# A tick's first projection ahead of the transposition of the mixed rows

### What does this kernel compute?

```python
def _L0_attn_ref(x, Wq, bq, Wk1, bk1, Wk2, bk2, Wv1, bv1, Wv2, bv2, g1, g2, g3, g4, ln_g, ln_b, Wo, bo):
    ...
    q = proj_heads(Wq, bq)                     # z = x + x @ W.T + b, 16 heads of 16
    k1, k2, v1, v2 = (the same with the other weights)
    S1 = jnp.einsum('bhnd,bhne->bhde', k1, v1) / n
    S2 = jnp.einsum('bhnd,bhne->bhde', k2, v2) / n
    ...
    out = y1 * gr(g1) + y2 * gr(g2) + y3 * gr(g3) + y4 * gr(g4)
    mu = out.mean(axis=-1, keepdims=True)
    var = jnp.mean((out - mu) ** 2, axis=-1, keepdims=True)
    out = (out - mu) * jax.lax.rsqrt(var + LN_EPS) * ln_g + ln_b
    return out @ Wo.T + bo
```

### What does the change do?

`projected(0)` (the tile one tick back) and `turned` (the tile three ticks back) change places in the lists of TensorE, ScalarE and VectorE. No instruction is added or taken away.

```diff
-            ticks(act, [(4, routed), (1, transposed), (3, norm_mixed), (3, mixed), (3, turned), (1, projected(0)), (0, norm),
+            ticks(act, [(4, routed), (1, transposed), (3, norm_mixed), (3, mixed), (1, projected(0)), (3, turned), (0, norm),
...
-                        (3, turned), (1, projected(0)), (4, split_pieces(dve, experts_weights.gate_up_low)),
+                        (1, projected(0)), (3, turned), (4, split_pieces(dve, experts_weights.gate_up_low)),
...
-            ticks(pe, [(4, routed), (1, transposed), (2, squares), (3, turned), (1, projected(0)),
+            ticks(pe, [(4, routed), (1, transposed), (2, squares), (1, projected(0)), (3, turned),
                        (4, logit), (5, position), (3, output), (1, queries), (1, projected(1)),
                        (0, last_norm), (2, mix)], last_norm_end)
```

### Where does the old version spend its time?

The page is one execution under the profiler, slowest core; times in us unless marked ns, Lnnn a source line. Parts: engine busy times, 40 slices in busy tenths (PEclk is TensorE's granted clock), DMA queues, the critical chain, the costliest instruction groups (busy, mean ns, idle before and its releaser), DMA issues. The chain is left out here.

```text
span 1258.7 us, 24405 instructions
## 1 busy us (share of the span) xinstructions
PE 1181.2 (94%) x7917; PEld 1065.2 (85%) x7917; DVE 922.1 (73%) x1652; ACT 832.1 (66%) x1465; POOL 376.9 (30%) x413
## 2 busy tenths in 40 slices
PE   7999999999999999999878999975999999999995
PEld 6989999999999999999767777863889889889885
DVE  1477787777777877777656777764888888888883
ACT  1367787877787788877645454532677777777764
POOL 2000000000000000000011454465186676676675
PEclk9999999999999999999999999976999999999998
DMA  4497999899989985655310111113565576566563
GB/s 171 150 301 227 243 250 245 246 250 244 246 246 247 245 230 175 199 183 175 96 51 1 36 50 42 42 64 109 177 161 162 137 173 158 146 169 168 147 146 36
DMA packets 103989, 205.77 MB, mean 163 GB/s; under 512 B 18665, under 2 KB 45553, under 8 KB 103922
## 3 DMA queue, kind: packets, MB, share of 16 engines
q1 hardware_dynamic: 81010, 166.78, 43.3%
q0 software_dynamic: 22912, 38.17, 15.9%
HBM read 164.93 MB, written 42.12 MB: 164 GB/s over the span
## 5 line engine op out<-in xcount | busy, mean ns | idle before, releaser
L493 DVE TENSOR_TENSOR n_lo<-n_raw,n_hi 112x1024 fp32r<-112x1024 f32 x128 | 156.3, 1221 | 14.9 <-ACT n_hi L368 14.7
L631 PE MATMUL ps_m<-v_hi,w_hi 128*128 128x256 f32 x512 | 150.1, 293 | 4.5 <-DVE w_lo L498 4.5
L498 DVE TENSOR_TENSOR w_lo<-ps_v,w_hi 128x512 fp32r<-128x512 f32 x128 | 87.7, 685 | 89.1 <-ACT w_hi L380 89.1
L1472 POOL DMA_DIRECT2D r_xs<-a_bias_row x40 | 24.5, 612 | 413.0 <-PE ps_s L598 413.0
L631 PE MATMUL ps_m<-v_hi,w_lo 128*128 128x256 f32 x512 | 144.8, 283 | 0.0
L631 PE MATMUL ps_m<-v_lo,w_hi 128*128 128x256 f32 x512 | 144.7, 283 | 0.0
L598 PE MATMUL ps_s<-halves,g_hi 128*128 128x404 f32 x512 | 141.5, 357 | 0.2 <-DVE halves L488 0.2
L1815 POOL DMA_INDIRECT out<-e_y,e_token x64 | 112.7, 1761 | 84.0 <-ACT e_y L1869 66.0
L368 ACT ACTIVATE n_hi<-n_raw 112x1024 fp32r<-112x1024 f32 x128 | 135.1, 1055 | 1.1 <-DMA n_raw<-ctxN 1.1
L488 DVE TENSOR_TENSOR halves<-stage,halves 128x1616 fp32r<-128x1616 f32 x64 | 117.8, 1841 | 14.9 <-ACT halves L361 14.9
L1890 ACT ACTIVATE stage<-e_ps_u,e_gub 128x512 f32<-128x512 f32 (+1 forms) x96 | 59.3, 618 | 102.9 <-PE e_ps_u L2031 58.2
(11 more groups left out here) (282 smaller groups left out, 3360.4 us busy)
## 6 DMA issues: line engine op xcount, KB each, us to landing
stage<-ctxT SPq DMA_DIRECT2D x64, 808.0 KB, 6.7
n_raw<-ctxN SPq DMA_DIRECT2D x64, 448.0 KB, 5.8
n_raw<-ctxN SPq DMA_DIRECT2D x64, 384.0 KB, 7.0
e_gu_raw<-gu SPq DMA_DIRECT2D x48, 512.0 KB, 5.1
r_xs<-a_bias_row POOLq DMA_DIRECT2D x40, 514.0 KB, 4.6
e_dn_raw<-dn SPq DMA_DIRECT2D x24, 512.0 KB, 4.5
e_x_raw<-r_xs SPq DMA_DIRECT2D x16, 514.0 KB, 4.8
rows<-ws_w SPq DMA_DIRECT2D x4, 1024.0 KB, 7.3
```

What stands on the lines that cost most here:

```text
L493: dve.tensor_tensor(n_lo[b][:, :, :], n_raw[c % 2][:, :, b, :], n_hi[b][:, :, :].bitcast(F32), ALU.subtract).then_inc(n_lo_done, 1)
L498: dve.tensor_tensor(w_lo[c % 2][:, :, :, b, :].rearrange("p h k q -> p k h q"), ps_v[b][:, :].rearrange("p (k h q) -> p k h q", k=CT, h=2) ...
L631: mm = pe.matmul(ps_m[:, 0:D], x[:, h, k, :, :], y[:, ft, :], start=c == 0 and h == 0 and k == 0 and i == 0, stop=c == CH - 1 and h == 1 a ...
```

### How long did it take before?

| what | value |
|---|---|
| time, median of 3 runs | 1263.65 us (1261.68 to 1263.81) |
| the profiled execution | 1260.47 us, span 1258.7 us |
| TensorE busy over the span | 1181.2 us (94%) |
| VectorE busy, ScalarE busy | 922.1 us (73%), 832.1 us (66%) |
| stretch 720 to 740 us: TensorE, VectorE, ScalarE busy | 18.80, 15.45, 10.30 us |
| TensorE clock granted in that stretch | 1.00 |

### What did the forecast say?

The prediction took TensorE, the busiest engine, to set the middle stage's tick (about 11.5 us). A filled pause of 0.8 us and a new one of 1.1 to 1.2 gave +0.3 us in fourteen ticks, +4.2: 1267.8 us, range 1263.6 to 1271.5.

### Did it help?

The kernel now needs 0.64% more time.

The changed kernel takes 1270.24 us (median of 8 runs, 1267.6 to 1274.87) against 1263.41 us for the kernel before on the same chip: the ratio is 1.0064, with a 95% interval of 1.0049 to 1.0079. It is slower by about 7 us. The execution that was profiled took 1273.38 us, one of the longer ones; its span is 1271.7 us.

A forecast was written before the change was run, and what follows sets the result against it.

The forecast's parts named there:

- The filled pause: TensorE, before the mixed rows' transposition: the projection fills the wait for ScalarE's normalised rows, 0.78 us per tick on average.
- The new pause in front of the output product: TensorE, middle stage: output product waits for the transposed rows' low copy, 3.86 us after projection start; pause 1.1 to 1.2 us.
- the hand-over that I estimated at 0.05 us: Between the transposed rows' low copy and TensorE's output product: 0.05 us, counted within the 3.86 us from the projection's start.
- Fourteen ticks of it, +4.2 us: Middle stage: each of the fourteen ticks holding both pieces becomes 0.3 us longer, +4.2 us in all.
- The step that failed: TensorE, later in the tick: nothing gives the added 0.3 us back, as it runs on without a pause of this size.
- The other side that I named: Transposed rows' copies less delayed on VectorE and ScalarE: pause 0.5 us, tick 0.3 us shorter, 1259.5 us; faster by over 0.2%: 0.10.

### Why was the prediction right, and what its sum left out?

**The cause.** The kernel became slower (1270.24 us against 1263.41) because the change moved the copies, not because it moved the projection. With the projection ahead of the transposition on TensorE alone, and ScalarE and VectorE in their old order, the kernel took 1257.87 us, 5.6 us less than before. With the copies' order added (the change), it took 1268.5 us beside it, 10.6 us more. With the copies' order changed and TensorE's left as it was, it took 1295.33 us, 31.9 us more than before. The output product needs the low half of the transposed rows; with the projection's high copy (0.60 us) and low copy (0.69 us) ahead of it, that half is ready 3.7 us after the projection starts, and TensorE has only about 2.9 us of other work until then. It stands still for 0.92 us in each steady tick, and in some ticks its granted clock falls to 0.50 behind that pause: in the profiled execution the middle stage lost 7.3 us, of which 2.7 are the new order itself and 4.7 the low clock.

**The filled pause: right.** I said that TensorE's wait for the normalised rows, 0.86 us in the tick I read, would go. In the changed kernel the transposition follows the projection with no idle time.

**The new pause in front of the output product: right, a little large.** I put 3.86 us from projection to output product and a pause of 1.1 to 1.2 us; the trace has 3.79 and 0.92. TensorE had 2.87 us of other work in between, not the 2.70 that I counted; the hand-over that I estimated at 0.05 us was 0.14, but the copies came sooner than in my sum. I took 0.3 us more for a tick; an undisturbed tick takes 11.83 us against a mean of 11.54, so 0.29.

**Fourteen ticks of it, +4.2 us: too large.** Only the eleven steady ticks pay 0.29 us, 3.2 us together. The first three ticks in which both pieces stand take 36.6 us before and 36.1 us after, 0.5 us less, not 0.9 more: TensorE there also waited 1.39 and 1.21 us for the rows of the router (`a_xf`), and in the changed kernel these waits are 0 and 0.60 us. The order by itself thus costs 2.7 us in the stage.

**The step that failed: the sum held each tick's work to be fixed, and had no term for the clock.** I wrote that TensorE runs on for the rest of the tick and gives nothing back. It runs on, but in some ticks at half the clock. Three ticks of the profiled execution take 13.4 us instead of 11.8, which is 4.7 us, nearly two thirds of the 7.3 us that the stage lost. With seven matmuls of 256 columns put into the pause, and the wait itself left as it was, the clock stayed at 1.00 in all steady ticks of the trace and the kernel took 1265.18 us, 3.3 us less than the change beside it. About 0.8 us of that is an earlier start of the output product, so by the medians the clock is worth some 2.5 us (an estimate), less than in the profiled execution, which is one of the longer ones. So the pause costs twice: the time of the wait, and then the clock. The Trainium skill, page "TensorE: Matmul & The Clock Gate", section "A second HAM failure mode: psum-queue depth-cycling", tells of another kernel, one that cycles through PSUM banks, in which TensorE's short idle times between groups of matmuls come often enough that its clock goes back and forth between its two levels. The trace agrees in this: with no idle time over 0.92 us in the steady ticks, the clock goes between 1.00 and 0.50. The time came out at 1270.24 us, 2.4 us above my 1267.8, because the missing term (4.7 us in that execution) is larger than what I counted too much (1.5 us). That these two partly cancel is luck.

**The other side that I named: it did not come, and it needs the old order of the copies.** If the copies of the transposed rows were less delayed than I counted, a pause of only 0.5 us was to give 1259.5 us. In the changed kernel the pause is 0.92 us. With the new order on TensorE alone it is 0.24 us and the time 1257.87 us.

**What stays open.** In the changed kernel the steady ticks have the same pause, 0.91 or 0.92 us, and only some have a drop; which ones differs between two executions. The runs don't show what decides it. The length of a pause alone does not: the kernel before has pauses of 0.60 to 0.87 us in its steady ticks and of 1.39 and 1.21 us in its first ones, and the changed kernel has one of 1.52 us in the first tick that holds both pieces, all with the clock at 1.00 behind them. One difference is that the pause before lies between two groups of large matmuls, while the new one follows the router's ten products of 8 columns. That this is the reason is not shown. It is also not shown that the kernel before never has a drop: one execution of it was profiled, at 1260.47 us, and of the twenty run beside the experiments the six longest (1265.8 to 1267.04 us) had a mean granted clock of 0.973 or 0.974, the others 0.976 to 0.979. That mean doesn't say where the clock was low: the profiled execution with the new order on TensorE alone also has 0.974, and 1.00 in all its steady ticks. Nor was ScalarE's order tried without VectorE's.

### What carries over to other kernels?

When work is moved ahead on one engine to fill a pause, ask for each other engine of the chain whether its order must move too. Here only the producer's order paid: the copies that the next product waits for should stay ahead of those that are needed later. And when a change moves TensorE's pause, price not only the idle time: look at the granted clock in the ticks behind it, as behind a pause of under 1 us some ticks became 1.6 us longer.

### What did the runs show of the hardware?

- The granted clock fell to 0.50 with TensorE busy for 11.1 of 12 us in the tick, for 3.5 us at a time (772.6 to 776.1), after a pause of only 0.91 us. With a pause of 0.60 to 0.90 us and one of 1.13 us in each steady tick (the new order for the copies alone) it fell seven times, twice for 3 to 4 us and five times for nearly 7.
- Matmuls that only keep TensorE at work were worth more than they cost: 7 in each tick, and the changed kernel 3.3 us faster, of which about 0.8 us is the earlier start of the output product.
- Two kernels with the same order of instructions up to there left the low clock at the start of the stage at different times (about 653 and 660 us), a difference of 2.5 us that is not the change's.
